# The last chunk of a cross-attention kernel: another place for the closing product, for the normalization's transposes, and for the second batch's division

**Trace summary.** How to read it: one execution, slowest core, us unless ns; L and a number is a source line. 1 busy time by engine, 2 the same in 40 slices (tenths; PEclk the granted TensorE clock), 3 DMA queues, 4 the chain that set the end, 5 groups by cost and what they waited for, 6 DMA issues and landing times.

```text
span 593.0 us, 11594 instructions
## 1 busy us (share of the span) xinstructions
PE 546.4 (92%) x4378; PEld 293.0 (49%) x4378; DVE 463.5 (78%) x650; ACT 393.2 (66%) x803; POOL 183.2 (31%) x228
## 2 busy tenths in 40 slices
PE   2788999999999999999999998788999988989996
PEld 0343343343333333333333334366776755968885
DVE  4697988989999999999999995564455558595455
ACT  1335888888988888888888888533476552444431
POOL 6000002202320232023112303502366552177752
PEclk9899999999999999999999999888999999799999
DMA  8953421121111111111111020100241030032101
GB/s 313 227 111 131 101 48 31 32 43 33 19 17 32 20 25 24 31 33 19 16 32 34 4 87 19 41 1 19 63 134 28 10 106 2 1 107 81 54 2 35
DMA packets 35082, 32.07 MB, mean 54 GB/s; under 512 B 18770, under 2 KB 27476, under 8 KB 34004
## 3 DMA queue, kind: packets, MB, share of 16 engines
q1 hardware_dynamic: 35028, 31.34, 20.3%
HBM read 20.78 MB, written 0.52 MB: 36 GB/s over the span
## 4 chain that ended last, share of the span: by engine, by line
PE 48%; DVE 44%; DMA 3%; issue 3%; ACT 2%; SPq 0%; POOL 0%; DVEq 0%; ACTq 0%
DVE mxp L1369 34%; PE bank L791 9%; PE bank L802 8%; PE pairS L878 5%; PE pairS L1043 5%; PE bank L1061 3%; PE pairS L928 3%; PE bank L955 2%; PE bank L1043 2%; PE bank L941 2%; PE bank L734 2%; DMA ctx<-ctxT 2%; DVE Pb L1449 1%; DMA qparts<-mcols 1%; PE bank L964 1%
## 5 line engine op out<-in xcount | busy, mean ns | idle before, releaser
L1369 DVE TENSOR_REDUCE mxp<-pairS 128x1 f32<-128x1024 f32 x256 | 308.2, 1222 | 19.4 <-PE pairS L785 18.2
L1158 ACT ACTIVATE Pb<-bank 128x512 f32<-128x512 f32 x500 | 271.9, 598 | 42.2 <-PE bank L791 13.1
L791 PE MATMUL bank<-qparts,kparts 64*128 64x512 f32 x500 | 182.8, 448 | 9.0 <-DVE mxp L1369 2.9
L785 PE MATMUL pairS<-kparts,qparts 64*128 64x512 f32 x512 | 183.7, 450 | 4.3 <-DVE mxp L1369 3.3
L802 PE MATMUL bank<-Pb,V 128*32 128x256 f32 x2048 | 159.2, 391 | 1.0 <-ACT accS L1144 1.0
L791 PEld LDWEIGHTS bank<-qparts,kparts 64*128 64x128 f32 x500 | 74.8, 185 | 111.6 <-ACT Pb L1158 57.3
L802 PEld LDWEIGHTS bank<-Pb,V 128*32 128x32 f32 x2048 | 43.0, 108 | 87.9 <-issue 42.3
L785 PEld LDWEIGHTS pairS<-kparts,qparts 64*128 64x128 f32 x512 | 74.9, 184 | 10.5 <-DVE mxp L1369 4.7
L584 POOL CAST mcols<-mneg 128x3 fp32r<-128x3 f32 (+1 forms) x22 | 4.1, 186 | 169.1 <-DVE mneg L1380 169.1
L602 POOL TENSOR_TENSOR Pb<-Pb,srd 128x512 f32<-128x512 f32 x32 | 33.3, 1039 | 57.1 <-DVE srd L1443 56.7
L1438 DVE TENSOR_REDUCE smx<-pairS 128x2 f32<-128x512 f32 x32 | 21.8, 687 | 30.7 <-PE pairS L928 30.6
(11 more groups left out here) (194 smaller groups left out, 771.4 us busy)
## 6 DMA issues: line engine op xcount, KB each, us to landing
ctx<-ctxT SPq DMA_DIRECT2D x4, 2048.0 KB, 10.2
wU<-w_up SPq DMA_DIRECT2D x18, 256.0 KB, 3.2
quarters<-accS SPq DMA_DIRECT2D x45, 64.0 KB, 2.0
wD<-w_down SPq DMA_DIRECT2D x18, 128.0 KB, 2.4
wA<-w_qk SPq DMA_DIRECT2D x8, 256.0 KB, 2.9
qparts<-mcols SPq DMA_DIRECT2D x88, 0.5 KB, 2.0
wO<-w_out SPq DMA_DIRECT2D x8, 128.0 KB, 2.1
kparts<-kvh SPq DMA_DIRECT2D x32, 32.0 KB, 2.0
```

The costliest lines, as they stand in the source:

```text
L785: last = mm(dst[:, i * 512:(i + 1) * 512], qparts[rows, at:at + P], kparts[c // NCH][rows, k:k + 512], start=True, stop=True)
L791: mm(dst[:], kparts[g // NCH][rows, s * P:(s + 1) * P], qparts[rows, g * CW:(g + 1) * CW], start=True, stop=True).then_inc(exp_filled, 1)
L1158: A(PT[:, s % 8, :], src, ACT.Exp, scale=1.0 / np.sqrt(XD)).then_inc(exp_free, 1)
L1369: nc.vector.reduce_max(mxp[:, c % 2 * NBLK + blk, kp:kp + 1], pairS[n % 2][:], AX).then_inc(max_free, 1)
```

**Old kernel.**

| | us |
|---|---|
| median of 3 runs | 595.99 |
| lowest and highest run | 595.51, 597.63 |
| the profiled execution, its own time | 594.74 |
| its span in the profile | 593.0 |
| last chunk's loop, first scores to its last weighted values | 359.61 to 383.2 of the span |
| self-attention's first product to batch 1's closing product | 383.14 to 396.75 of the span |

**Computes.**

```python
x = x + xattn(layernorm(x), ctx, ctx)      # 16 heads of 16, one k and v for all heads, softmax over 8192 rows
x = x + attn(layernorm(x), W_qkv, b, ...)  # 16 heads of 64 over the 256 tokens
x = x + ffn(layernorm(x), ...)             # 16 experts, 4 used for a token, and a shared expert
# xattn: out = softmax(q k^T / 4) v, per head; then out @ w_concat
# layernorm: (x - mean) / sqrt(var + 1e-5)
```

**Modification.** Two of the three numbers change, and the second batch's division moves from behind VectorE's loop to its `PARTS_AT` place.

```diff
-CLOSE_AT, MEAN_AT, PARTS_AT = 0, 9, 21
+CLOSE_AT, MEAN_AT, PARTS_AT = 0, 3, 18
@@ VectorE, loop over the tiles
                     if s == PARTS_AT and g == NCHUNK - 1:
                         x_parts(OFF[:, 0:512])
                         TS(bq8[:], bqkv[:, 0, :], 1.0 / np.sqrt(AD), None, ALU.mult).then_inc(bq_done, 1)
+                        divide(1)
@@ VectorE, behind the loop
             dve.wait_ge(late_in, 16 * 6)
             k_move(0, first, 1, PJ[1])
-            divide(1)
             dve.wait_ge(accT_ps, 1)
             sums_rows(NCHUNK - 1, bank[0], o_done)
```

**Outcome.** New time over old: 0.988, so faster.

The changed kernel took 590.34 us in the median of 10 runs (584.9 to 592.87), the kernel before 597.19 us in 10 runs beside them (593.69 to 600.24). The ratio is 0.988, with a 95% interval from 0.9838 to 0.9922: 6.85 us less. The profiled execution has a span of 589.6 us against 593.0.

A forecast was written before the change was run, and what follows sets the result against it. The prediction took the chain shared by TensorE (48%) and VectorE (44%) as the bound. Gains of 4.57, 1.38 and 1.39 us, 7.3 us together, brought the median from 595.99 to 588.7 us, range 587.0 to 591.2.

The forecast's parts named there:

- the second rival: Second closing product: the clock falls there all the same from low activity ahead, gain there 0, median 590.1 us; chance 0.24.
- the fourth rival: Loop's end: another wait, from a 9.26 us normalization or GpSimd's low halves 1 to 3 us late; 589.6 to 592; chance 0.10.
- The product costs TensorE nothing at its new place: Closing product moved from tile 8 to tile 2: its 2.00 us only change sides of tile 8; TensorE gains and loses nothing.
- first term: Last chunk, up to the first product of values: wait of 3.72 us and low clock gone, 11.20 us become 6.63, gain 4.57.
- The normalization takes 4.7 us beside an idle GpSimd: Batch 0's normalization on VectorE: 4.7 us instead of 9.26, as GpSimd has no work at the new place.
- The sum: All gains together, 4.57 + 1.38 + 1.39 = 7.3 us off the profiled execution's 594.74 us; median 588.7 us.
- The margin of 0.1 us: First product of values: TensorE could start at 378.57, GpSimd's low value weights come at 378.45, so no wait was counted.
- The transposes' place: Norm transposes moved from tile 20 to 18: rows ready 3.6 us before TensorE gets there, so the 3.72 us wait is gone.
- Second term: From first product of values to turned sums: division moved ahead of the loop's end, 8.54 us become 7.16, gain 1.38.
- The rival in which it blocks VectorE: Division at its new place waits for the sums' DMAs and blocks VectorE: slower or the same, up to 599 us; chance 0.05.
- Third term: Second closing product: full clock once the 1.39 us idle ahead is gone, 2.00 us instead of 3.39, gain 1.39 or nothing.

**Why the prediction was right.**

It said 588.7 us, within 587.0 to 591.2, and faster by 7.3 us; measured are 590.34 and 6.85 us. Of the 1.6 us between the two times 1.2 are the base: the forecast was laid on a median of 595.99 us of three runs, and ten runs of the kernel before gave 597.19. By its time alone the result would speak for the second rival (590.1), in which the clock falls all the same, and the interval of the ratio, some 4.7 to 9.7 us less, holds both; only the profile tells them apart. Of the rivals none came about as a whole: the clock stayed up at the second closing product, and of the fourth rival's late low halves 0.74 us were seen. From 370 to 385 us the granted clock was 1.00, as forecast.

- **The product costs TensorE nothing at its new place.** Right: tile 8 at 6.55 us for 6.62. The run with the product alone shows that its place gives the whole first term.
- **The normalization takes 4.7 us beside an idle GpSimd.** Right, 4.70. That GpSimd was what stretched it is shown by putting GpSimd's work back: 6.42 us, with long operations that end as the additions do. How much of the first term is this shortening is an estimate: the rows were ready 8.83 us sooner behind the first scores (7.16 for 15.99), 4.27 of them by the product's place. At 9.26 us from 2.46 they would have been ready at 11.72, 1.1 us behind the transposes' turn at 10.66. So the sooner start gives most of it.
- **First term, 4.57 us.** Measured 4.40 at V. Two errors nearly cancel. TensorE was through with the loop 0.57 us sooner than I put it (380.12, which is 18.39 us behind the first scores, for 18.96). The sum had the transposes' 0.63 us on top of the rounds, but the weighted values from 368.95 to 379.05 come every 2.02 us with the transposes among them: ScalarE is busy 9.86 of the 10 us from 369 to 379 and sets this pace, and the transposes fit into what TensorE has to spare. And it then waited 0.74 us for `wVl`, for which I had counted nothing. GpSimd's first addition came 10.19 us behind the first scores, 0.35 later than laid out. In the seven other executions with the product moved and GpSimd's list as it was or with work added, the wait was 0.30 to 0.86 us. The margin of 0.1 us was the weakest place of the sum; the prediction said of it that each further delay of GpSimd's chain is a wait of TensorE's. That the term came out within 0.2 us is luck in part.
- **The transposes' place.** The prediction didn't price it apart from the product. Its worth is nothing with the product, and in the one profile without it the stage is 2.2 us longer, 1.4 of them the longer wait.
- **Second term, 1.38 us.** Measured 8.54 - 7.09 = 1.45. The sums' DMAs let the division begin at 17.8 us, for 17.5 laid out, and it was over 3.4 us before `sums_rows` could begin. The rival in which it blocks VectorE had nearly 3 us to go.
- **Third term, 1.39 us.** Measured 1.40 for the product in the changed kernel, which takes 1.99 or 2.00 us in all ten executions without that wait. The term was a little too small: the low stretch also held up the scores ahead of the product (1.38 us for 1.14), and from T to N the changed kernel has 8.17 us for 9.81, 1.64 less. The cause given, the idle time ahead of the product, is shown from both sides: with it the product took 3.39, 3.05 and 2.66 us (before, transposes alone, product alone), and filled with products it took 1.99. The second rival, that light work lowers the clock all the same, is out for this place, as the light work was there in all thirteen.
- **The sum.** 7.34 us forecast at N; 7.49, 7.78 and 7.87 measured in three executions of the changed kernel, against one of the kernel before. The first of them is 4.40, 1.45 and 1.64 us. The rest moved as a whole, as the prediction had it, but only up to the clock: some 0.4 us for each microsecond at the lower level, in amounts that differ from one execution of the same code to the next. The profiled pair shows 3.4 us of span, ten runs of each 6.85.

What stays open is the low stretch behind batch 1's transposes. It followed the unfilled wait of 1.7 us in nine of eleven profiled executions, not in those of the product alone and of GpSimd beside the normalization, and it was absent in both with the wait filled. That points to the idle time, as at the other place, but two executions don't show it. Not tried was a place for the closing product right behind the chunk's first group of weighted values, where it would no longer stand ahead of ScalarE's copy and so of GpSimd's chain.

**What to carry to other kernels.**

Count the gain of a moved operation on the engine that waits for its reader, not on the engine that makes it: this product cost TensorE the same 2 us in either place, and gave 4.4 us because VectorE's chain began sooner and, to a smaller part, ran beside an idle GpSimd. Moving the reader sooner without its input loses, so try the parts of such a change apart. When a wait goes, look which chain ends next, here GpSimd's at 0.7 us. Price a low stretch over the whole stage and not over one operation. And where the clock falls in code that nobody changed, compare stages counted from a common mark, and read the granted clock of the rest beside its time.

**What the hardware showed that I had not expected.**

- A low clock followed the wait of 1.39 us ahead of the second product in all three executions that had it, and in none of the ten others. Behind the wait of 4.02 us, with the division alone moved, the clock was not lower at once: the transposes right behind took 0.66 us, at a granted clock of 1.00 (376.7 to 377.3).
- With the product alone moved, the low clock came only 0.3 us behind the turned sums and was over before the product was; the product lost 0.67 us there and 1.40 us in the kernel before, but the scores ahead of it lost 0.94 and 0.24 us, so it comes to the same 1.6 us.
- Between executions of the same code, the stretch from 43 to 55 us ran at a granted clock of 1.00 or of 0.50, and the last chunk began at 358.5 or at 361.8 us.
